# Four-piece GpSimd operations, a one-tensor ratio, a second rotated-row buffer and later tail tasks in an attention and expert layer

### What does this kernel compute?

```python
q1, q2 = (_rope(q1, cos, sin), _rope(q2, cos, sin))
k1, k2 = (_rope(k1, cos, sin), _rope(k2, cos, sin))
s1 = einsum('bhtd,bhsd->bhts', q1, k1) * scale + mask
s2 = einsum('bhtd,bhsd->bhts', q2, k2) * scale + mask
diff = softmax(s1) - lam * softmax(s2)
out = einsum('bhts,bhsd->bhtd', diff, v)
...
x = _layernorm(x + attention(x)); x = _layernorm(x + experts(x))
```

### Which lines change?

GpSimd's three operations on 512 columns become four of 128 columns each, with the semaphore raised by the last. The ratio, one scalar_tensor_tensor over the one or two heads of a unit, becomes one tensor_scalar per head, whose tensor is sum1 and whose scalars are 1/sum2 and -lambda. `turned` has two buffers, so VectorE's rotation waits for the low part of the group before the last, and for the sum of the last (which reads `swapped`). In a step of TensorE, all tail tasks but the output projection now come after the projections and the values.

```diff
+PIECES = [slice(o, o + T // 4) for o in range(0, T, T // 4)]
...
-        turned = sb("turned", [P, T])
+        turned = [sb(f"turned{r}", [P, T]) for r in range(2)]
...
-            def rope(n, fill, kind):
+            def rope(n, r2, fill):
...
-                nc.gpsimd.tensor_tensor(swapped[:], swapped[:], sin, ALU.mult).then_inc(rope_step, 1)
+                for o in PIECES:
+                    ins = nc.gpsimd.tensor_tensor(swapped[:, o], swapped[:, o], sin[:, o], ALU.mult)
+                ins.then_inc(rope_step, 1)
                 pool.wait_ge(rope_step, n + 1)
-                nc.gpsimd.tensor_tensor(turned[:], turned[:], swapped[:], ALU.add).then_inc(rope_done, 1)
+                for o in PIECES:
+                    ins = nc.gpsimd.tensor_tensor(turned[r2][:, o], turned[r2][:, o], swapped[:, o], ALU.add)
+                ins.then_inc(rope_done, 1)
...
-                nc.gpsimd.tensor_tensor(parts[r2][:, 1, :], turned[:], parts[r2][:, 0, :].bitcast(F32),
-                                        ALU.subtract).then_inc(lo_done, 1)
+                for o in PIECES:
+                    ins = nc.gpsimd.tensor_tensor(parts[r2][:, 1, o], turned[r2][:, o], parts[r2][:, 0, o].bitcast(F32), ALU.subtract)
+                ins.then_inc(lo_done, 1)
...
                     if not first:
                         for task in TAIL_PE.get(s, []):
-                            tail_task(b - 1, 1 - par, task)
+                            if task[0] == "oproj":
+                                tail_task(b - 1, 1 - par, task)
                     for idx, c in parts_of(s, last, True):
                         project(b, first, idx, c)
...
                         values(*lagged(b, s, LAG_V, first), tile_no(b, s, LAG_V))
+                    if not first:
+                        for task in TAIL_PE.get(s, []):
+                            if task[0] != "oproj":
+                                tail_task(b - 1, 1 - par, task)
...
-            def rotate(n, fill, kind):
+            def rotate(n, r2, fill):
                 dve.wait_ge(prep_full, fill)
-                at_least(dve, lo_done, n)
+                at_least(dve, lo_done, n - 1)
+                apart(dve)
+                at_least(dve, rope_done, n)
+                apart(dve)
                 cos = rope_t[:, 0, :]
-                nc.vector.tensor_tensor(turned[:], prep[:], cos, ALU.mult)
+                nc.vector.tensor_tensor(turned[r2][:], prep[:], cos, ALU.mult)
...
-                nc.vector.scalar_tensor_tensor(out=rr[:, i, h0:h0 + nh], in0=L[:, i, 0, h0:h0 + nh],
-                                               scalar=neg_lam[:, 0:1], in1=Q[:, i, 1, h0:h0 + nh],
-                                               op0=ALU.mult, op1=ALU.mult).then_inc(rho_step, 1)
+                for h in heads:
+                    ins = nc.vector.tensor_scalar(rr[:, i, h:h + 1], L[:, i, 0, h:h + 1], Q[:, i, 1, h:h + 1],
+                                                  neg_lam[:, 0:1], ALU.mult, ALU.mult)
+                ins.then_inc(rho_step, 1)
```

### Where does the old version spend its time?

How to read it: one execution, slowest core, us unless ns; L and a number is a source line. 1 busy time by engine, 2 the same in 40 slices (tenths; PEclk the granted TensorE clock), 3 DMA queues, 4 the chain that set the end, 5 groups by cost and what they waited for, 6 DMA issues and landing times. The chain is left out here.

```text
span 1982.6 us, 36940 instructions
## 1 busy us (share of the span) xinstructions
PE 1681.3 (85%) x9718; PEld 1251.6 (63%) x9719; DVE 1394.1 (70%) x3225; ACT 1166.2 (59%) x3388; POOL 578.0 (29%) x471
## 2 busy tenths in 40 slices
PE   4878898898899899889889889873999999999800
PEld 3556556656566655656656665543999999999700
DVE  4998888988888988888898898744333333333377
ACT  2777878877788788787887887832222222222133
POOL 0322322522432432241251252012533342100075
PEclk8999999999999999999999999985999999999955
DMA  8764755765574574484575566014533344433187
GB/s 280 229 169 128 202 139 139 213 170 150 170 202 120 160 207 124 133 232 125 149 229 144 139 203 179 24 71 175 164 118 118 109 127 148 132 95 94 65 258 250
DMA packets 141462, 311.40 MB, mean 157 GB/s; under 512 B 16608, under 2 KB 19296, under 8 KB 140160
## 3 DMA queue, kind: packets, MB, share of 16 engines
q1 hardware_dynamic: 111264, 231.64, 41.3%
q0 software_dynamic: 15072, 50.74, 7.7%
q10 hardware_dynamic: 14976, 27.27, 3.6%
HBM read 207.87 MB, written 101.71 MB: 156 GB/s over the span
## 5 line engine op out<-in xcount | busy, mean ns | idle before, releaser
L856 ACT ACTIVATE expd<-S,neg_max 128x128 f32<-128x128 f32 (+3 forms) x1024 | 530.9, 535 | 152.5 <-DVE neg_max L1042 151.3
L1042 DVE TENSOR_REDUCE neg_max<-S 128x2 f32<-128x768 f32 (+3 forms) x384 | 399.5, 1040 | 144.9 <-PE S L664 135.7
L1073 DVE SCALAR_TENSOR_TENSOR mixed<-expd,rho 128x384 f32<-128x384 f32 (+3 forms) x512 | 338.8, 681 | 0.0
L660 PE MATMUL S<-kT,qT 128*128 128x256 f32 (+2 forms) x1024 | 276.7, 373 | 30.0 <-DMA qT<-parts_rows 18.2
L675 PE MATMUL PTp<-ident,mixed 128*128 128x128 f32 x1280 | 211.7, 280 | 57.4 <-DVE mixed L1073 53.0
L868 ACT ACTIVATE probsT<-PTp 128x512 f32<-128x512 f32 (+2 forms) x384 | 205.2, 534 | 91.3 <-PE PTp L675 88.8
L1529 ACT ACTIVATE xT_hi<-xTp 128x512 fp32r<-128x512 f32 x72 | 43.1, 599 | 357.9 <-DVE yo L1710 352.0
L660 PEld LDWEIGHTS S<-kT,qT 128*128 128x128 f32 x1024 | 162.5, 193 | 132.5 <-issue 92.0
L722 PE MATMUL tail<-wo,ctxT 128*128 128x512 f32 x464 | 218.9, 595 | 0.3
L856 ACT ACTIVATION_READ_ACCUMULATOR expd<-S,neg_max 128x1 f32 x1024 | 216.7, 212 | 0.0
L555 POOL TENSOR_TENSOR swapped<-swapped,rope_t 128x512 f32<-128x512 f32 x77 | 99.1, 1287 | 397.2 <-DVE swapped L1035 397.2
(11 more groups left out here) (245 smaller groups left out, 3632.7 us busy)
## 6 DMA issues: line engine op xcount, KB each, us to landing
qT<-parts_rows SPq DMA_DIRECT2D x256, 256.0 KB, 4.5
parts_rows<-parts SPq DMA_DIRECT2D x160, 256.0 KB, 2.8
wqk<-wqk_split SPq DMA_DIRECT2D x75, 512.0 KB, 6.1
xin<-expert_in_rows SPq DMA_DIRECT2D x72, 256.0 KB, 3.0
expert_out_rows<-yo ACTq DMA_DIRECT2D x72, 256.0 KB, 3.2
kT<-parts_rows SPq DMA_DIRECT2D x64, 256.0 KB, 4.2
x<-in_x SPq DMA_DIRECT2D x8, 1024.0 KB, 7.2
x_rows<-x SPq DMA_DIRECT2D x8, 1024.0 KB, 7.3
```

The source lines that it names most:

```text
L660: nc.tensor.matmul(S[s % 2][:, k * slot:k * slot + w], qT[kv % 2][:, 2 * h + c, i * P:(i + 1) * P], kT[kv][:, c, 0:w], start=(k % per_bank ...
L856: ex = nc.scalar.activation(expd[s % 3][:, k * slot:k * slot + w], S[s % 2][:, k * slot:k * slot + w], ACT.Exp, bias=neg_max[s % 3][:, k:k ...
L1042: nc.vector.tensor_reduce(neg_max[s % 3][:, 0:k], v, AX, ALU.max, negate=True).then_inc(max_ready, 1)
L1073: ins = nc.vector.scalar_tensor_tensor(out=mixed[sl % 3][:, a * 256:a * 256 + w], in0=e2, scalar=rr[:, i, h:h + 1], in1=e1, op0=ALU.mult, ...
```

### What were the times without the change?

| what | value |
|---|---|
| time, median of 3 runs | 1994.56 us (1994.23 to 1994.79) |
| profiled execution, span from first to last instruction | 1982.6 us |
| TensorE matmul busy | 1681.3 us (85%) |
| VectorE busy | 1394.1 us (70%) |
| ScalarE busy | 1166.2 us (59%) |
| GpSimd busy | 578.0 us (29%) |
| from 260 to 420 us: TensorE, VectorE, ScalarE, GpSimd busy | 147.28, 140.50, 128.88, 50.74 of 160 us |
| mean granted TensorE clock | 0.947 |

### Faster or slower?

Run time stayed within half a per cent, down by 0.41%.

The changed kernel takes 1987.71 us (median of 20 runs, 1982.58 to 1992.56) against 1994.26 us before (20 runs). The ratio is 0.9959 with a 95% interval of 0.9947 to 0.9972: 0.4% faster, some 8 us (the two medians differ by 6.6 us).

What follows compares the result with a forecast made beforehand. VectorE's lateness was taken to reach the path that sets the end, through TensorE's 53.0 us wait for the mixed probabilities. The sum was 1994.6 - 30 - 5, about 1959 us, between 1928 and 1987 us.

Steps and rivals of the forecast that it cites:

- main term: Attention stage: GpSimd's pieces and the new ratio spare VectorE waiting, of which 25 to 35 us reaches the end; 30 in the sum.
- VectorE stands still while GpSimd's instruction runs: VectorE instructions with two on-chip tensors, ratios and mixes, wait until GpSimd's running instruction ends; together about 100 us lost.
- The pieces free half to two thirds of the lost time: Four GpSimd pieces let VectorE in after a quarter of the time; 50 to 65 us of the loss goes.
- 512 tensor_scalars at a similar price each: On VectorE they replace 384 ratios, gaining only the lost waiting and giving some back in count.
- Half of VectorE's saving reaches the end: VectorE also waits for TensorE in turn, so perhaps half its saving reaches the end: 25 to 35 us.
- Small tail tasks give 5 us: TensorE's tail tasks, whose wait for ScalarE's copies is 14.7 us, now stand behind projections and values: 5 us gained.
- The second buffer gives about nothing: The second buffer of rotated rows gives about nothing, since no wait for it was seen.
- The strongest way to the other side: Pieces cost much more than a quarter, GpSimd meets more VectorE instructions, late tail tasks hold ScalarE: about 2010 us; slower 0.09.

### Why the prediction had the right direction and a far too large size

The main cause of the measured 0.4% is the place of TensorE's small tail tasks, the transposes and small products that finish the sequence before and that now stand behind the values in a step. With that alone changed the kernel took 0.9927 of the time before (0.9897 to 0.9956), and with everything changed but that, 1.001 (0.9977 to 1.0042). The pieces of GpSimd and the new ratio, for which the forecast of 1959 us had reserved 30 of its 35 us, brought nothing at the end. The direction came out right through the small term of 5 us; as far as the main term goes, that was luck.

- **VectorE stands still while GpSimd's instruction runs: right.** A ratio that meets GpSimd took up to 1.254 us, alone 0.21 us. Sorted by overlap with GpSimd's tensor_tensors in the trace before, ratios and mixes lost 36 and 75 us, 111 us together; the forecast had estimated 100 us. It got there by errors that partly cancel: it took 0.29 us as the price of a free narrow mix, which is half of two that overlap, while one by itself takes 0.34 us, so the narrow mixes lost 28 us and not 34 us; the wider ones lost 47 us and not 33 us. With GpSimd's operations cut to 32 of 512 columns VectorE's busy time fell by 105.5 us. The Trainium skill, "SBUF — State Buffer", section "SBUF: two separate sides", says that VectorE with two inputs in SBUF and GpSimd take a shared pair of ports as an exclusive lock for a whole instruction. The trace agrees: a ratio took 1.25 us beside a GpSimd addition of 1.61 us before, and after the change none of the ratios with one tensor operand took over 0.275 us.

- **The pieces free half to two thirds of the lost time: right for the mixes, wrong for the ratios.** The mixes' loss fell from 75 to 27 us, and their total by 48 us. The step "512 tensor_scalars at a similar price each" failed. One takes 0.266 us, the old form 0.21 us alone. So 512 of them, some overlapping in pairs, take 125.4 us, more than the 117.8 us of the 384 old ones with all their standing still. VectorE's saving was 36 us and not 50 to 65 us.

- **Half of VectorE's saving reaches the end: this is the step that failed most.** The forecast concluded from TensorE's longest wait, 53.0 us for the mixes, that VectorE sets the end. With GpSimd cut to 32 columns and nearly all blocking removed, 105.5 us of VectorE's work gave 22 to 27 us of time, a fifth to a quarter; VectorE waited longer for TensorE's scores instead, 208.1 us and not 135.7 us. With the whole change the wait for the mixes fell by 24.5 us and other waits took its place; with the new order alone it stayed at 54.3 us, and the kernel was at least as fast. For the pieces and the new ratio the share was about nil. With the pieces, the second buffer and the new order, but the old ratio, the kernel took 0.9928 of the time before (0.9904 to 0.9952), and with the new order alone 0.9927.

- **Where the pieces' gain went: into a stretch held by transfers.** Of the 48 steps of a sequence, 3 to 8 got 1.9 us shorter together, 9 to 11 2.7 us longer. There TensorE waits for the next weights, 20.2 us in all, a wait that the kernel before did not show among its large ones. With these weights asked for ahead, step 9 became 3.0 us shorter and step 11 2.6 us longer, because the wait for the rotated rows of q rose from 18.7 to 36.9 us, and the time stayed (0.9963, 0.9939 to 0.9988). With the first of the two waits gone, the second took its place. A rise of 1.4 us comes without the pieces too: with GpSimd's operations whole again in the changed kernel, and also with the kernel before on 32 columns, where GpSimd's chain is far shorter, the three steps took 11.05 us and not the 9.68 us of before. Whether the rest of the 2.7 us is due to the longer GpSimd chain (four pieces take about 1.9 us, one whole operation 1.29 us, and the transfers start behind it) or to other delays in the queue was not separated. In the first sequence, which has no tail tasks, the pieces do show: 142.4 us before, 138.4 us with the change, 144.8 us with the order alone, each in one execution.

- **The clock took part of it too.** Ahead of one of these waits for weights, of 2.48 us, the granted clock is 1.0, and behind it 0.50 from 687.0 to 688.5 us, the lower of the two levels (1.2 of 2.4 GHz). Over the six middle sequences the clock fell from 0.991 to 0.982, and TensorE's busy time for the same work rose from 145.2 to 146.2 us a sequence.

- **Small tail tasks give 5 us: right in sign, too small.** Alone the order is worth 0.73% (0.44 to 1.03%), 15 us by the ratio and 12 us by the medians. The forecast took the order's worth from the wait it saw, 14.7 us in all, and cut it to a third. But with the order alone that wait fell to 2.1 us, and step 39, where it lay, from 5.17 to 3.01 us, 13 us over six sequences; a part went back in the steps behind, so that steps 36 to 43 together became 1.5 us shorter. Most of it is the wait itself: in four of six sequences the clock stayed up before the change too, and the step took 4.60 to 4.67 us. In the other two the clock fell behind the idle time, the 16 matmuls took 3.0 us and not 1.95 us, and the step about 6.3 us.

- **The second buffer gives about nothing:** not tried by itself. It is in every variant of the changed kernel. In the changed kernel VectorE's rotation waits 2.7 us in all for GpSimd's low part, a wait that the trace before does not show.

- **The strongest way to the other side** was half seen: a piece does cost more than a quarter (0.46 us and not 0.32 us), GpSimd ran 127 us longer in all, and its operations ran beside 224 mixes and not 162. Late tail tasks, which this case also counted as a cost, were the gain: without the new order the change is worth nothing (1.001), and the order paid for the rest.

The new ratio may even cost: with whole GpSimd operations and the new order it left the kernel at 1.0039 of before (1.0012 to 1.0066), where the order alone gives 0.9927. The two differ in the new ratio and the second buffer. The mixes then took 354.3 us, 15.5 us more than before the change. As many of them lost time (128 of the 512 took over 0.06 us more than a free one, before 126), each on average more; none was held by a GpSimd operation that a ratio just ahead of it had met, so the wait is not simply handed from a ratio to the next mix, and why it grew stays open.

### What carries over to other kernels?

Before pricing a saving on an engine that is not the busiest, look step by step at which wait ends last, and follow the chain a few steps on: here the engine's time fell by 36 us, and what it gained in some steps was lost again a few steps on, where two transfers hold the pace. An in-order engine should do work that is ready before a task that waits for another engine: one reordering without any saved work was worth more than the saving on VectorE. An operation that no longer waits may leave its neighbours waiting longer, so the price that counts is that of all together: with whole GpSimd operations the ratios waited no more, and mixes and ratios still took 479 us where they had taken 457 us.

### What did the runs show of the hardware?

- GpSimd's tensor_tensor has a part that does not shrink with its size: median 0.460 us at 128 columns and 1.287 us at 512, which gives 2.15 us per 1000 columns and 0.18 us for each instruction, estimated from these two; at 32 columns it gives 0.25 us, and the first two operations took 0.252 and 0.253 us on average, the third 0.280 us.
- A tensor_scalar on one column with two scalars read from memory takes 0.266 us on VectorE, a scalar_tensor_tensor on one or two columns 0.21 us when alone, a reciprocal on two 0.157 us. On so few columns the form sets the cost more than the size: a reciprocal on four takes 0.168 us.
- VectorE's operations with an operand from PSUM, its reciprocals and its shuffles were not slowed by GpSimd: the maxima of 1024 columns took 1.22 us with GpSimd's tensor_tensors beside them and 1.22 us without, the reciprocals on two columns 0.157 us either way, and the shuffles 0.73 us either way after the change.
- The same idle time did not always lower TensorE's clock: behind 1.84 to 1.94 us of idling in step 39 before the change, the granted clock stayed at 1.0 in four of six sequences and fell to 0.5 in two.
